# Gated linear attention with a mixture of experts: another order of the products in an attention step, and other PSUM banks for the dense ones

**Profiler page.** The page is one execution under the profiler, slowest core; times in us unless marked ns, Lnnn a source line. Parts: engine busy times, 40 slices in busy tenths (PEclk is TensorE's granted clock), DMA queues, the critical chain, the costliest instruction groups (busy, mean ns, idle before and its releaser), DMA issues. The chain is left out here.

```text
span 3569.0 us, 129826 instructions
## 1 busy us (share of the span) xinstructions
PE 3238.3 (91%) x51114; PEld 2769.3 (78%) x51114; DVE 2515.5 (70%) x6738; ACT 1817.0 (51%) x4493; POOL 1239.5 (35%) x1122
## 2 busy tenths in 40 slices
PE   6999989989999988898999999999995999999999
PEld 5777777878787777787777778877774877777777
DVE  5676767676767766676767667666674787878787
ACT  4566656555556655565656656566562222222221
POOL 3333333334334433333333334434321222222222
PEclk9999999999999999999999999999997999999999
DMA  4222222222222222222222222222221111111110
GB/s 136 73 74 71 72 74 71 71 74 68 74 68 77 85 72 69 74 69 71 76 69 74 74 68 74 68 77 84 67 71 66 43 42 42 43 37 48 37 48 24
DMA packets 158631, 238.73 MB, mean 67 GB/s; under 512 B 30232, under 2 KB 82504, under 8 KB 157768
## 3 DMA queue, kind: packets, MB, share of 16 engines
q1 hardware_dynamic: 158024, 230.33, 20.1%
HBM read 194.58 MB, written 35.67 MB: 65 GB/s over the span
## 5 line engine op out<-in xcount | busy, mean ns | idle before, releaser
L442 POOL TENSOR_TENSOR oT_lo<-oT,oT_hi 128x512 fp32r<-128x512 f32 x256 | 331.2, 1294 | 1486.3 <-ACT oT_hi L526 1460.9
L543 ACT ACTIVATE kd_sb<-bank_scores,decay 128x64 f32<-128x64 f32 x2048 | 447.0, 329 | 644.4 <-PE bank_scores L741 641.4
L896 DVE SCALAR_TENSOR_TENSOR s_mid<-s_mid,lam_bc,bank_nums 128x65 f32<-128x65 f32 x1280 | 361.4, 282 | 46.9 <-DVE s_mid L896 1.4
L450 POOL TENSOR_TENSOR qs_sb<-lam_bc,qk_sb 128x512 f32<-128x512 f32 x256 | 336.0, 1312 | 156.3 <-PE bank_nums L725 118.6
L741 PE MATMUL bank_scores<-qk_sb 64*64 64x128 f32 x8192 | 343.1, 272 | 30.7 <-issue 30.6
L896 DVE SCALAR_TENSOR_TENSOR s_mid<-carry,lam_bc,bank_nums 128x65 f32<-128x65 f32 x256 | 72.3, 282 | 422.7 <-PE bank_dense L732 421.2
L508 ACT ACTIVATE qk_sb<-bank 128x512 f32<-128x512 f32 x512 | 318.4, 622 | 35.3 <-PE bank L582 17.8
L915 DVE TENSOR_TENSOR_SCAN decay<-a_bc,eye 128x512 f32<-128x512 f32 x256 | 316.6, 1237 | 23.6 <-DMA a_bc<-rows_dram 23.6
L510 ACT ACTIVATE qk_sb<-qk_sb 128x512 f32<-128x512 f32 x512 | 324.2, 633 | 16.3
L525 ACT ACTIVATE oT<-bank 128x512 f32<-128x512 f32 x256 | 153.0, 598 | 304.1 <-PE bank L707 303.3
L1268 DVE SCALAR_TENSOR_TENSOR acc<-bank,comb,acc 128x256 f32<-128x256 f32 x512 | 229.7, 475 | 100.9 <-ACT acc L1136 91.3
(11 more groups left out here) (217 smaller groups left out, 9604.4 us busy)
## 6 DMA issues: line engine op xcount, KB each, us to landing
a_bc<-rows_dram SPq DMA_DIRECT2D x512, 128.0 KB, 2.9
lam_bc<-rows_dram SPq DMA_DIRECT2D x512, 128.0 KB, 2.9
x_in<-in_L_attn_x_dram SPq DMA_DIRECT2D x32, 512.0 KB, 6.3
x_res<-in_L_attn_x_dram SPq DMA_DIRECT2D x32, 512.0 KB, 3.9
x_dram<-x_res SPq DMA_DIRECT2D x32, 512.0 KB, 3.4
x<-x_dram SPq DMA_DIRECT2D x32, 512.0 KB, 3.3
out_dram<-x SPq DMA_DIRECT2D x32, 512.0 KB, 2.9
ew_raw<-in_L_ffn_expert_W_dram SPq DMA_DIRECT2D x8, 256.0 KB, 5.8
```

The source lines that it names most:

```text
L442: pool.tensor_tensor(oT_lo[:, u, :], oT32[:, :], oT_hi[:, u, :].bitcast(F32), ALU.subtract).then_inc(oT_lo_ready, 1)
L450: pool.tensor_tensor(qs_sb[:, na, :], lam_bc[na][:, :], q_sb, ALU.mult).then_inc(qs_ready, 1)
L543: ins = act.activation(kd_sb[:, t, hd * DH:(hd + 1) * DH], KTR[:, hd, t * CK:(t + 1) * CK], ACT.Copy, scale=decay[:, hd, t, CK - 1:CK])
L896: dve.scalar_tensor_tensor(dst, src, lam_bc[nb][:, (ch + 1) * CK - 1:(ch + 1) * CK], U[ch], ALU.mult, ALU.add).then_inc(state_step, 1)
```

**Timings so far.**

| what | value |
| --- | --- |
| time, median of 3 runs (lowest to highest) | 3577.42 us (3575.98 to 3580.57) |
| the profiled execution: its own time, and the span of its trace | 3570.81 us, 3569.0 us |
| TensorE busy (share of the span) | 3238.3 us (91%) |
| VectorE busy | 2515.5 us (70%) |
| ScalarE busy | 1817.0 us (51%) |
| GpSimd busy | 1239.5 us (35%) |

**Computes.**

```python
q = elu(h @ Wq) + 1;  k = elu(h @ Wk) + 1;  v = h @ Wv      # per head, width 64
a = sigmoid(h @ Wa + ba + 2.0)                              # one decay per token and head
def step(carry, inp):                                       # over the 2048 tokens
    S, z = carry
    qt, kt, vt, at = inp
    S = at[..., None, None] * S + kt[..., :, None] * vt[..., None, :]
    z = at[..., None] * z + kt
    num = einsum('bhk,bhkv->bhv', qt, S)
    den = einsum('bhk,bhk->bh', qt, z) + 1e-6
    return (S, z), num / den[..., None]
x = x + ga * (out @ Wo)
```

**Change tried.** On TensorE, the entry products, all eight state inputs, the weighted values and (but for u = 0) the output transposes now come right behind the projections; the dense jobs follow, and all scores stand at the end of the step. v's products go to k's bank, once k is finished, or in one case to q's; both halves of wo go to q's bank; the output transposes go to a half of the scores' bank, or to k's at u = 0; U has a two-bank tile of its own. On VectorE the scan of the decays is followed by the state chain, and the work on dense results comes behind it. ScalarE copies the output transposes ahead of the dense results, and GpSimd scales q before it forms the low part of the output. The jobs of a group are dealt out anew. No operation is added or left out.

```diff
-DENSE_JOBS = {(0, 0): ("wo", -1, 1), (0, 1): ("v", 0, 5), (1, 0): ("v", 0, 6), (1, 1): ("h", 1, 0), (2, 0): ("v", 0, 7),
-              (2, 1): ("z", 1, 0), (3, 0): ("v", 1, 0), (3, 1): ("a", 1, 0), (4, 0): ("v", 1, 1), (5, 0): ("v", 1, 2),
-              (6, 0): ("v", 1, 3), (7, 0): ("v", 1, 4), (7, 1): ("wo", 0, 0)}
+DENSE_JOBS = {(0, 0): ("h", 1, 0), (0, 1): ("wo", -1, 1), (1, 0): ("v", 0, 6), (1, 1): ("v", 0, 7), (2, 0): ("v", 1, 0),
+              (2, 1): ("z", 1, 0), (3, 0): ("v", 1, 1), (3, 1): ("a", 1, 0), (4, 0): ("v", 1, 2), (5, 0): ("v", 1, 3),
+              (6, 0): ("v", 1, 4), (7, 0): ("v", 1, 5), (7, 1): ("wo", 0, 0)}
...
-        Q, K, SCORES, EXTRA, NUM = bank
-        U_REST, DENSE = EXTRA[:, 0, :], EXTRA[:, 1, :]
+        Q, K, SCORES, EXTRA, NUM = bank[0][:, :], bank[1][:, :], *bank[2:]
+        U_ODD, U_EVEN = EXTRA[:, 0, :], EXTRA[:, 1, :]
         KTR, S = SCORES[:, :, 0:GT // 2], SCORES[:, :, GT // 2:GT]
-        HT = [U_REST, Q]
+        HT = [K, SCORES[:, 1, :]]
         MODS, GATES = SCORES[:, 0, :], NUM[:, 0, :]
         KTR_S = SCORES[:, :, :].rearrange("p h (x t i) -> p h x t i", x=2, t=NCH)
-        U_IN_NUM = 6
-        U = [NUM[:, ch % 2, (NCH + ch // 2) * VW:(NCH + ch // 2 + 1) * VW] if ch < U_IN_NUM
-             else U_REST[:, (ch - U_IN_NUM) * VW:(ch - U_IN_NUM + 1) * VW] for ch in range(NCK)]
+        U = [(U_EVEN, U_ODD)[ch % 2][:, ch // 2 * VW:(ch // 2 + 1) * VW] for ch in range(NCK)]
+        def o_bank(u):
+
+            return SCORES[:, 0, :] if u else K
+
...
-                if exists(T):
-
-                    pool.wait_ge(oT32_ready, n + 1)
-                    pool.wait_ge(oT_hi_ready, n + 1)
-                    pool.tensor_tensor(oT_lo[:, u, :], oT32[:, :], oT_hi[:, u, :].bitcast(F32), ALU.subtract).then_inc(oT_lo_ready, 1)
...
-                if u == 7 and exists(T + 2):
+                if u == 0 and exists(T + 1):
+                    for kt in range(KT):
+                        h_low(T + 1, 1 - s, kt)
+                if exists(T):
+
+                    pool.wait_ge(oT32_ready, n + 1)
+                    pool.wait_ge(oT_hi_ready, n + 1)
+                    pool.tensor_tensor(oT_lo[:, u, :], oT32[:, :], oT_hi[:, u, :].bitcast(F32), ALU.subtract).then_inc(oT_lo_ready, 1)
+                if u == 6 and exists(T + 2):
                     reciprocal_deviation(T + 2)
                     ln_apply(T + 2, (0, 1))
-                if u == 0 and exists(T + 1) and not leads(T):
-                    ln_apply(T + 1, (2, 3))
-                if u == 1 and exists(T + 1):
-                    for kt in range(KT):
-                        h_low(T + 1, 1 - s, kt)
+                if u == 7 and exists(T + 2):
+                    ln_apply(T + 2, (2, 3))
...
-                               (Q if half == 1 and t == 1 else DENSE)[:, :].rearrange("p (h d) -> p h d", d=DH), ACT.Copy).then_inc(v_ready, 1)
+                               (Q if half == 1 and t == 3 else K)[:, :].rearrange("p (h d) -> p h d", d=DH), ACT.Copy).then_inc(v_ready, 1)
...
+                def output_copies():
+                    if exists(T):
+                        after(act, oT_lo_ready, n)
+                        act.wait_ge(oT_ps, n + 1)
+                        act.activation(oT32[:, :], o_bank(u), ACT.Copy).then_inc(oT32_ready, 1)
+                        act.activation(oT_hi[:, u, :], o_bank(u), ACT.Copy).then_inc(oT_hi_ready, 1)
+
+                if u:
+                    output_copies()
                 dense_out(T, s, u, 0)
-                if exists(T):
-
-                    after(act, oT_lo_ready, n)
-                    act.wait_ge(oT_ps, n + 1)
-                    act.activation(oT32[:, :], K[:, :], ACT.Copy).then_inc(oT32_ready, 1)
-                    act.activation(oT_hi[:, u, :], K[:, :], ACT.Copy).then_inc(oT_hi_ready, 1)
                 dense_out(T, s, u, 1)
+                if not u:
+                    output_copies()
...
 
+            def k_bank_free(T, u):
+
+                if u == 0 and exists(T):
+                    after(pe, v_ready, T * 8 + 6)
+                if u == 1 and exists(T):
+                    pe.wait_ge(oT_hi_ready, T * PAIRS + 1)
+                if u == 2 and exists(T):
+                    pe.wait_ge(v_ready, T * 8 + 7)
+                if u >= 3 and exists(T + 1):
+                    pe.wait_ge(v_ready, T * 8 + 8 + u - 2)
+
             def q_bank_free(T, u):
 
-                if u == 1 and exists(T):
-                    pe.wait_ge(v_ready, T * 8 + 6)
-                if u == 2 and exists(T + 1):
-                    pe.wait_ge(h32_ready, (T + 2) * 2)
+                if u == 0 and exists(T - 1):
+                    pe.wait_ge(wo_scaled, T * 2 - 1)
+                if u == 1 and exists(T - 1):
+                    pe.wait_ge(wo_scaled, T * 2)
+                if u == 2 and exists(T):
+                    pe.wait_ge(v_ready, T * 8 + 8)
                 if u == 3 and exists(T + 1):
                     pe.wait_ge(zb_ready, T + 2)
                 if u == 4 and exists(T + 1):
                     pe.wait_ge(a_row_ready, T + 2)
                     pe.wait_ge(lam_row_ready, T + 2)
...
-                after(pe, state_step, ((T - 1) * PAIRS + 3) * NCK)
+                after(pe, v_ready, T * 8 - 2)
+                after(pe, kd_ready, T * PAIRS - 5)
+                after(pe, p_ready, T * PAIRS - 5)
                 pe.wait_ge(xn_ready, T + 1)
                 for kt in range(KT):
...
-                dst = Q if half == 1 and t == 1 else DENSE
+                dst = Q if half == 1 and t == 3 else K
                 if half == 1 and t == 2:
-                    after(pe, wo_scaled, T * 2)
-                after(pe, v_ready, n)
+                    pe.wait_ge(oT_hi_ready, T * PAIRS + 1)
+                    if exists(T + 1):
+                        pe.wait_ge(h32_ready, T * 2 + 3)
+                after(pe, v_ready, n - 1 if half == 1 and t == 3 else n)
                 if isinstance(T, int) and T == 0 and n == 0:
...
-                else:
-                    pe.wait_ge(v_ready, T * 8 + (13 if exists(T + 1) else 8))
                 for pt in range(PT):
                     if j == 0 and pt == PT - 1:
                         pe.wait_ge(oT_lo_ready, T * PAIRS + PAIRS)
                     for i in range(2):
...
                         tok = slice((2 * j + i) * CH, (2 * j + i + 1) * CH)
-                        dst = (Q, DENSE)[j][:, i * D:(i + 1) * D]
+                        dst = Q[:, i * D:(i + 1) * D]
                         pe.matmul(dst, oT_hi[:, pt, tok], wo_hi[:, pt, :], start=(pt == 0 and i == 0), stop=False)
...
                 sa = s if u + 3 < PAIRS else 1 - s
                 sc = s if u + 1 < PAIRS else 1 - s
                 rows = [slice(i * CK, (i + 1) * CK) for i in range(2)]
+                free = a if exists(Ta) or not isinstance(Ta, int) else max(0, min(a, NG * PAIRS))
                 if exists(Ta):
 
                     pe.wait_ge(h_lo_ready, Ta * 2 + 2)
                     if isinstance(Ta, int) and a == 0:
                         pe.wait_ge(lo_split, WK + 1)
-                    after(pe, oT_hi_ready, a - 3)
+                    k_bank_free(T, u)
                     project(Ta, sa, pa, "wk", K, k_ps)
...
                     project(Ta, sa, pa, "wq", Q, q_ps)
-                dense_job(T, s, u, 0)
-                if exists(T):
-
-                    if exists(Ta):
-                        pe.wait_ge(k_ready, a + 1)
-                    else:
-                        after(pe, oT_hi_ready, n)
-                    pe.wait_ge(o_ready, n + 1)
-                    for t in range(NCH):
-                        mm = pe.transpose(K[:, t * CH:(t + 1) * CH], o_sb[:, t, :], ident[:, :])
-                    mm.then_inc(oT_ps, 1)
-                if dense_at(T, s, u, 1)[0]:
-                    if exists(Ta):
-                        pe.wait_ge(q_ready, a + 1)
-                    else:
-                        q_bank_free(T, u)
-                dense_job(T, s, u, 1)
                 if exists(Tc):
 
                     pe.wait_ge(qs_ready, c + 1)
...
-                def entering(chunks, done):
-                    for ch in chunks:
-                        for hd in range(2):
-                            half, t = place(hd, ch)
-                            mm = pe.matmul(U[ch][rows[hd], :], kd_sb[rows[half], t, rows[hd]], v_sb[rows[half], t, v_col(pb, hd), :],
-                                           start=True, stop=True)
-                    mm.then_inc(done, 1)
-
-                def keys_and_scores(chunks):
-                    for ch in chunks:
-                        eye_q = qk_sb[:, 0:2 * (ch + 1) * CK].rearrange("p (x i) -> p x i", x=2)[:, :, 0:CK]
-                        for hd in range(2):
-                            half, t = place(hd, ch)
-                            mm = pe.matmul(KTR_S[rows[half], hd, :, t, :], k_sb[rows[hd], ch * CK:(ch + 1) * CK], eye_q[rows[hd], :, :],
```

(108 more changed lines are left out.)

**Forecast.** The prediction took TensorE to bound the attention phase, busy 77.17 of 83 us. Its sum was 3577 - 119 (wait for k) + 38 (given back) = 3496 us, with a range of 3410 to 3590.

**After the run.** The edit saved 3.4% of the run time.

The changed kernel takes 3456.84 us (median; 3454.79 to 3459.22) against 3576.89 us for the kernel before on the same chip: a ratio of 0.9664 with a 95% interval of 0.9649 to 0.9678. That is 120 us faster, where 81 us had been forecast.

The account below looks back on a forecast made before the run.

Parts of the forecast that it names:

- the moved products need only what the step before left: TensorE's entry products, state inputs and weighted values, put before the transposes, let the k chain run under them; no separate size.
- The term for k: Attention phase on TensorE: the output transposes' wait for finished k should go, 101.5 us in 2,300, scaled to 119 us.
- the one on issue stalls: TensorE's issue stalls in runs of small products, attention phase: left as they are, since the instructions stay; no gain counted.
- The term for what is given back: Two steps per group: decay logits and row scan behind the state chain, q's bank waiting; 0.6 us each, 38 us.
- The slower way: Loop through ScalarE no longer closes within TensorE's work: 0.8 us in 256 steps, 205 us, giving 3663; slower: 0.19.

**Why the prediction was right, and where a term was off.**

**The main cause of the 120 us: TensorE's idle time in the attention phase, above all its wait for VectorE to finish k.** In the trace before, the output transposes waited 116.3 us for it. In the trace after, the first value product waits 11.0 us for it, because entry products, state inputs, weighted values and transposes, some 2.1 us of work that doesn't need the new k, stand in between. Issue stalls fell from 113 to 40 us beside it, if 9.3 us more that the list calls issue are left out, which are waits for the output of the step before. That is 105 + 73 = 178 us less; new waits (26.3 us for VectorE's row scan, 14 us for output copies, the 9.3 us) and 21 us more of busy time took about 71 back, which leaves 107 of the 114 us by which the span of the trace fell. With those products (entry products, state inputs, weighted values) put back behind the dense jobs in three of eight steps the kernel took 3537 us instead of 3457, and the wait for k was 70.6 us, nearly all of it in these steps.

**The cover has two conditions.** The prediction said that the moved products need only what the step before left. That is true, but it took for granted that VectorE has left it in time. Moving only the entry products forward in the kernel before removed the wait for k and put 123 us of waits for the last step's output in its place: 3583 us, no gain. With all of the change but VectorE's order (dense results first, chain second, as before) it took 3563 us, with 97 us of waits at the entry products. With all of the change but the early state inputs it took 3682 us: the chain starts late, and TensorE waits 139 us for dense results of VectorE, against 27 us with the whole change; some 95 us more, by an estimate from the step times, were lost because the weighted values then stood right behind the entry products that they add to. So when any one of the three, placement on TensorE, early state inputs or an early chain, was taken out of the change (the placement in three of eight steps alone), two thirds of the gain or more went. The new banks, the order on ScalarE and GpSimd and the new dealing of the jobs were not taken out one by one; what each of them is worth is not shown.

**The term for k was right:** 119 us forecast, 116.3 us there, 105 of it gone.

**The step that failed is the one on issue stalls.** They were to stay as they are, since the instructions stay. They fell by 73 us, from 113 to 40, which is more than the whole miss of 39 us. In the trace before 128 small products (the 64 x 64 ones, each issued 15 to 34 ns behind the last) follow one another in a step, and of 87 stalls over 0.25 us in the attention phase 75 stand inside such a run, most of them behind 80 to 130 products. The change cuts the run to 96 and 32. When the entry products alone were moved forward in the kernel before, which makes the same two lengths, the stalls fell from 113 to 53 us. When the run of 96 of the changed kernel was cut further by the transposes, they fell from 40 to 22 us. The time did not fall with them: two more passages between tile sizes in a step went with 51 us more of busy time. So stalls depend on how the products are placed and not only on their number, and mostly the shorter run had fewer. Two runs don't fit that rule: with runs of 128 back in three of eight steps the stalls were 35 us, and with VectorE's old order, at the run lengths of the changed kernel, 82 us. The cause of the stalls stays open; that the supply of instructions runs dry in a long run is an inference, and no run measured the supply itself.

**The term for what is given back was of the right size and incomplete.** It allowed 38 us for q's bank waiting for decay logits and row scan behind the chain, half for each; that wait is 27 us, 26.3 of it for the row scan and 0.8 for the decay logits. Another 14 us, waits of k's bank and of the scores for the output copies, were not in the sum, nor were the 9.3 us of waits for the last step's output and 21 us more of busy time, about 10 of these from a slower clock behind some long waits. So the errors cancelled in part: the stalls alone would have made the miss about 73 us. And the wait for the row scan has a cause that the prediction did not see: the chain begins in every second group with a clamp of 65 elements that takes 1.21 us instead of 0.3, because it runs beside GpSimd's scaling of q. With the clamp ahead of the scan of the decays the kernel took 3410 us.

**The slower way did not come about.** It had the scores at the end, the copies and the exponentials form a loop through ScalarE that no longer closes. After, ScalarE is busy for 53% of the span, and the waits that lead to it are 14 us in all. The loop that has no margin runs through VectorE: state inputs, chain, output, next entry products.

**What to carry to other kernels.**

Before independent work is moved under a wait, look at when its own inputs are ready, and move the producer with it: here the entry products moved forward on TensorE were worth nothing by themselves, the whole set with VectorE's chain started early gave 120 us, and with the chain's inputs left late it cost 107 us, in part because products that add to others then came right behind them. On an engine that works in order, put what closes the loop to the next step ahead of what only frees a bank, unless the bank is needed sooner. Long unbroken runs of very small products had the most issue stalls here, but each change of tile size that breaks them costs too (0.16 us in the step shown): cutting the run of 96 took 38 us of idle time away and added 51 us of busy time.

**What the runs showed of the hardware.**

**VectorE and GpSimd hold each other up, and who starts first decides.** With GpSimd's product running, the clamp took 1.20 us; alone it takes 0.30. With the clamp ahead, it is the scan or GpSimd that pays (kernel with the clamp first, two steps):

```profile
1040.47 1.30 POOL L447 TENSOR_TENSOR qs_sb<-lam_bc,qk_sb 128x512 f32<-128x512 f32 x1 [5.28 <-DVE qk_sb L934]
1040.53 2.32 DVE L942 TENSOR_TENSOR_SCAN decay<-a_bc,eye 128x512 f32<-128x512 f32 x1
...
1048.54 1.22 DVE L942 TENSOR_TENSOR_SCAN decay<-a_bc,eye 128x512 f32<-128x512 f32 x1
...
1048.78 2.05 POOL L447 TENSOR_TENSOR qs_sb<-lam_bc,qk_sb 128x512 f32<-128x512 f32 x1 [4.85 <-DMA lam_bc<-rows_dram]
```

Whichever comes second ends about a microsecond behind the end of the first, a little less than its own time alone: the scan of 1.22 us ends 1.08 us behind the product and takes 2.32 us, the product of 1.30 us ends 1.07 us behind the scan and takes 2.05 us. The change itself brought the two together: GpSimd's product takes 2038 ns on average after and took 1312 before. By the Trainium skill, SBUF — State Buffer, Who interferes with whom, the two engines share a pair of ports under an exclusive lock, and the order of issue decides who is held up. These rows agree in the main; with a wait for the whole of the other instruction the second would have taken 0.14 and 0.23 us longer than it did.

**A long wait can cost more than its length.** TensorE works without a wait from 728.43 to 733.14 us, waits 1.83 us for the row scan, and then the projections' matmuls take 0.63 us in place of 0.40, for about three microseconds (timeline and window of the changed kernel):

```profile
734.97 0.64 PE L587 MATMUL bank<-h_hi,wq_hi 128*128 128x512 f32 x1 [1.83 <-DVE lam_row L885]
```

```profile
735.00:740.00 5.00, 5.00 (x106) 3.91 (x107) 3.30 (x8) 1.23 (x2) 0.09 (x1) 0.66 0.24 64
```

The column behind the busy times is the granted clock, 0.66 of 2.4 GHz on average in these 5 us, where 100 to 2500 us as a whole has 0.99; a part of it ran at the lower level, 1.2 GHz. It does not follow every such wait: the one that ends at 1049.06 is as long, and the matmuls after it take 0.40 us. Summed over 5 us windows from 100 to 2500 us, the time lost to the lower clock is, by an estimate from the granted clock, 7 us before, 17 us after, and 5 us with the clamp first. Six of the ten falls after come right behind a wait of 1.83 us for the row scan; with the clamp first these waits are at most 1.1 us and none of the falls that are left follows one. That is part of why that one instruction gave 47 us.

**Instructions come in blocks.** The profile's instruction queue q8 moved 6.85 MB in 418 packets before, 16.4 KB each. The Trainium skill, Runtime: NRT & Kernel Launch, Instruction fetch mechanics, has the blocks at 16 KiB, which agrees, and the crossing into the next one as mostly hidden; in this case 113 us of issue stalls before, and 40 us after, were not hidden, if they are of this kind, which no run shows.
